# Cross-attention and quantised feed-forward on one Trainium2 core: the prologue in another order, the last stage in halves, and the product of value and output weights made before the main loop

### What does this kernel compute?

```
q = ln(x) @ Wq;  k = context @ Wk;  v = context @ Wv        # per head
x = x + softmax(q k^T / 8) v @ Wout + bout
xq = fake_quant(ln(x));  g = xq @ wq(w_gate)^T;  u = xq @ wq(w_up)^T
x = x + fake_quant(silu(g) * u) @ wq(w_down)^T              # 352 inner columns
```

### Which lines change?

- **Loads.** `wvT` and `wout` are issued right after piece 0 of the first context has landed, ahead of `load_ctxT(1)`; SP then waits for piece 2 before it issues `load_ctxT(1)` and the rest.
- **Prologue.** DVE copies piece 1 of `ctxT_hi` (POOL did) and runs the Newton step before its first maximum. POOL waits for the shift, copies piece 2 only, and subtracts in three pieces. PE has one filler less at the start, one less after the first half of `wqk`, two less ahead of the first maxima and three more before their piece 2. After two groups of maxima PE makes `wvo`, ACT copies it out (after `xn`), and PE waits for that before it transposes x, since both use the same PSUM banks. The maxima of group 2 come before `query(0)`; `query(5)` goes into step 0 of the loop; ACT copies head 3 before the row of maxima, head 5 and the first piece of the second context later than before. `wvo` leaves steps 22 and 23.
- **Tail.** The reciprocals of the last batch are taken once for both halves. The residual is added by PE, as a first matmul of the identity with `xb` into the projection's bank; DVE takes the statistics straight from PSUM and keeps `x1` later. The first gate product is made in halves, the first as soon as half of x is quantised; the tiles go in the order 0, 2, 1; DVE multiplies half of tile 2 (POOL did both) and collects the maxima in two extra columns of `hh`. ACT turns the middle tile of the quantised `hh` back to bfloat16 (DVE did).

```diff
             sp.wait_ge(first_ctxT_loaded[0], 16)
+            sp.dma_start(wvT[:, :, :], wvT_d).then_inc(s.vo_loaded, 16)
+            sp.dma_start(wout[:, :, :], wout_d).then_inc(s.vo_loaded, 16)
+            sp.wait_ge(first_ctxT_loaded[2], 16)
             load_ctxT(1)
             load_ctx(0)
             load_nat(0)
             load_ctx(1)
             load_nat(1)
-            sp.dma_start(wvT[:, :, :], wvT_d).then_inc(s.vo_loaded, 16)
-            sp.dma_start(wout[:, :, :], wout_d).then_inc(s.vo_loaded, 16)
...
-            for k in range(1, NM):
-                pool.wait_ge(first_ctxT_loaded[k], 16)
-                pool.tensor_copy(ctxT_hi[0][0:C, key_piece(k)], ctxT_in[0][:, key_piece(k)]).then_inc(s.ctxT0_rest_made, 1)
-                pool.wait_ge(s.ctxT0_rest_made, k)
+            pool.wait_ge(s.shift_made, 1)
+            pool.wait_ge(first_ctxT_loaded[2], 16)
+            pool.tensor_copy(ctxT_hi[0][0:C, key_piece(2)], ctxT_in[0][:, key_piece(2)]).then_inc(s.ctxT0_rest_made, 1)
             pool.wait_ge(s.ctxT0_hi_made, 1)
-            pool.tensor_tensor(ctxT_lo[0][:, :], ctxT_in[0][:, :], ctxT_hi[0][0:C, :], ALU.subtract)\
-                .then_inc(s.first_ctxT_lo_made, 1)
+            pool.wait_ge(s.ctxT0_rest_made, 2)
+            for k in range(NM):
+                pool.tensor_tensor(ctxT_lo[0][:, key_piece(k)], ctxT_in[0][:, key_piece(k)], ctxT_hi[0][0:C, key_piece(k)],
+                                   ALU.subtract).then_inc(s.first_ctxT_lo_made, 1)
...
+            act.wait_ge(s.wvo_made, 1)
+            for par in range(2):
+                act.activation(wvo[:, par, :, :], p_s[par][0:C, :].rearrange("p (j c) -> p j c", c=D), ACT.Copy)\
+                    .then_inc(s.wvo_copied, 1)
             act.wait_ge(s.xnT_made, 2)
...
             for h in range(3):
                 split_q(h)
-            ctxT1_hi(0)
+            split_q(3)
             row_copy(0, slice(0, 3 * GQ))
-            split_q(3)
             row_copy(1, slice(3 * GQ, HQ))
             split_q(4)
-            split_q(5)
+            ctxT1_hi(0)
...
+                if n == 0:
+                    split_q(5)
...
+            for k, cols in enumerate(HALVES):
+                act.wait_ge(s.gate_made, k + 1)
+                act.activation(silu[:, 0, cols], g0_banks[k][:, cols], ACT.Silu, scale=xscale[:, 0:1])\
+                    .then_inc(s.silu_made, 1)
...
+            act.wait_ge(s.h8_made, 1)
+            act.activation(hq[:, 1, :], h8[:, 1, :], ACT.Copy).then_inc(s.h1_quantised, 1)
...
             dve.tensor_copy(ctxT_hi[0][0:C, key_piece(0)], ctxT_in[0][:, key_piece(0)]).then_inc(s.ctxT0_hi_made, 1)
+            dve.wait_ge(first_ctxT_loaded[1], 16)
+            dve.tensor_copy(ctxT_hi[0][0:C, key_piece(1)], ctxT_in[0][:, key_piece(1)]).then_inc(s.ctxT0_rest_made, 1)
...
             dve.wait_ge(s.ln_step, 3)
             dve.wait_ge(s.pow_made, 2)
-            first_chunk(0)
             newton(dve, rstd[:, 1:PAIRS], nt[:, 1:PAIRS], veps[:, 1:PAIRS], s.ln_step, 3)
             dve.scalar_tensor_tensor(nt[:, 1:PAIRS], mv[:, 1:PAIRS, 0], -1.0, rstd[:, 1:PAIRS], ALU.mult, ALU.mult)\
                 .then_inc(s.shift_made, 1)
-            first_chunk(1)
-            first_chunk(2)
+            for k in range(NM):
+                first_chunk(k)
...
-                invert(*halves[0])
-                rows(*halves[0])
-                invert(*halves[1])
-                scale(*halves[0])
-                rows(*halves[1])
-                scale(*halves[1])
+                invert()
+                for half in halves:
+                    rows(*half)
+                    scale(*half)
...
             normalise_last()
-            for step in range(4):
-                residual(PAIRS - 1, step, last=True)
-
+
+            dve.wait_ge(s.projected, PAIRS)
+            dve.bn_stats(stats2[:, :], p_x[0:TOK, 0:D]).then_inc(s.ln2_step, 1)
+            dve.wait_ge(s.ln2_step, 4 * PAIRS - 3)
+            dve.bn_aggr(mv2[:, :], stats2[:, :]).then_inc(s.ln2_step, 1)
             dve.wait_ge(s.ln2_step, 4 * PAIRS - 2)
-            dve.tensor_scalar(x1_now[:, :], x1_now[:, :], mv2[:, 0:1], None, ALU.subtract).then_inc(s.xmax_step, 1)
+            dve.tensor_scalar(veps2[:, :], mv2[:, 1:2], EPS, None, ALU.add).then_inc(s.veps2_made, 1)
+            dve.tensor_scalar(x1_now[:, :], p_x[0:TOK, 0:D], mv2[:, 0:1], None, ALU.subtract).then_inc(s.xmax_step, 1)
...
+            dve.tensor_copy(x1[:, PAIRS - 1, :], p_x[0:TOK, 0:D]).then_inc(s.x1_kept, 1)
...
+            multiply(0, own, 1, 1)
+            multiply(0, others, 2, 1)
+            multiply(2, own, 3, 2)
+            dve.wait_ge(s.h_made, 2)
             largest(0, 0)
...
+            multiply(1, slice(0, ALLTOK), 4, 3)
+            dve.wait_ge(s.h_made, 3)
+            dve.wait_ge(s.last_h_made, 1)
+            largest(1, 2)
+            dve.wait_ge(s.h_made, 4)
+            dve.wait_ge(s.h_step, 2)
+            dve.reduce_max(hmax1[:, :], hh[:, 1, :], AX.X, apply_absolute_value=True).then_inc(s.hmax_ready, 1)
...
-            busy(7, p_x)
+            busy(6, p_x)
...
                     last.then_inc(s.wqk_made, 1)
-                    if j == 1:
-                        busy(1, p_x)
...
                     if g == 0:
+                        if k == 2:
+                            busy(3, p_nb[1])
                         wait_ctxT_hi(pe, 0, k)
...
+                pe.wait_ge(s.x1_made, p)
+                pe.matmul(p_x[0:TOK, 0:D], ident[0:TOK, 0:TOK], xb[:, p, :], start=True, stop=False)
                 for h in range(H):
...
                 pe.wait_ge(s.vo_loaded, 32)
-                pe.wait_ge(s.attn_made, 1)
                 for j in range(HP):
-                    for k, bank in enumerate((p_o[0], p_x)):
+                    for k, bank in enumerate(p_s):
...
-            busy(2, p_nb[1])
             first_max_chunks(0)
             first_max_chunks(1)
             pe.wait_ge(s.first_q_full_made, 3)
+            weights_vo()
+            pe.wait_ge(s.wvo_copied, 2)
             for p in range(1, PAIRS):
                 pe.wait_ge(s.xn_made, p)
                 last = pe.transpose(p_s[1][:, (p - 1) * TOK:p * TOK], xn[:, p, :], ident[0:TOK, 0:TOK])
             last.then_inc(s.xnT_made, 1)
+            first_max_chunks(2)
             query(0)
-            first_max_chunks(2)
             query(1)
             first_max_chunks(3)
             query(2)
             query(3)
-            query(4)
             for g in range(G - 1):
+                if g == 0:
+                    pe.wait_ge(s.first_max_made, G - 1)
                 last = row(g)
             last.then_inc(s.row_made, 1)
-            query(5)
+            query(4)
...
-                if b == 0 and t in (1, 2):
+                if b == 0 and t < 3:
                     query(5 + t)
-                if b == 1 and t == T - 2:
-                    weights_vo()
...
+            for k, cols in enumerate(HALVES):
+                pe.wait_ge(s.x_quantised, k + 1)
+                pe.matmul(g0_banks[k][:, cols], wgT[:, 0:128], xq[:, cols], start=True, stop=True).then_inc(s.gate_made, 1)
+            up(0)
+            gate(2)
+            for k in (1, 0):
+                last = pe.matmul(u2_banks[k][0:96, HALVES[k]], wuT[:, 256:F], xq[:, HALVES[k]], start=True, stop=True)
+            last.then_inc(s.up_made, 1)
+            gate(1)
+            up(1)
```

More of the change, by code:

```diff
@@ L359, in _ @@
             pool.wait_ge(s.up2_made, 1)
-            for cols in HALVES:
-                pool.tensor_tensor(hh[0:96, 2, cols], silu[0:96, 2, cols], up2[:, cols], ALU.mult)\
-                    .then_inc(s.last_h_made, 1)
+            pool.tensor_tensor(hh[0:96, 2, HALVES[1]], silu[0:96, 2, HALVES[1]], up2[:, HALVES[1]], ALU.mult)\
+                .then_inc(s.last_h_made, 1)
         @block.scalar
@@ L449, in _ @@
                     split_q(5 + t)
[L450 to L454, removed]
                 if b == 1 and t == 2:
@@ L639, in columns, with invert @@
                     dve.transpose(den_t[:, cols], p_o[1][C:128, cols]).then_inc(step[k], 1)
-                def invert(k, cols, blocks, heads):
-                    dve.wait_ge(step[k], 1)
+                def invert():
+                    for k in range(2):
+                        dve.wait_ge(step[k], 1)
                     for r in range(0, C, 32):
-                        dve.reciprocal(inv_t[r:r + 32, blocks],
-                                       den_t[:, cols].rearrange("p (k j) -> p k j", j=32)[:, :, 0]).then_inc(step[k], 1)
+                        dve.reciprocal(inv_t[r:r + 32, :], den_t[:, :].rearrange("p (k j) -> p k j", j=32)[:, :, 0])\
+                            .then_inc(step[0], 1)
                 def rows(k, cols, blocks, heads):
-                    dve.wait_ge(step[k], 4)
+                    dve.wait_ge(step[0], 4)
                     dve.transpose(inv[:, cols], inv_t[:, blocks].unsqueeze(2).to_broadcast([C, n_blocks, 32]))\
```

(34 more changed lines are left out.)

83 lines of the change are left out of this document (34 added, 49 removed).

### What does the profiler show before the change?

The page is one execution under the profiler, slowest core; times in us unless marked ns, Lnnn a source line. Parts: engine busy times, 40 slices in busy tenths (PEclk is TensorE's granted clock), DMA queues, the critical chain, the costliest instruction groups (busy, mean ns, idle before and its releaser), DMA issues.

```text
span 194.9 us, 2766 instructions
## 1 busy us (share of the span) xinstructions
PE 183.9 (94%) x883; PEld 142.8 (73%) x883; DVE 152.1 (78%) x323; ACT 123.3 (63%) x257; POOL 128.3 (66%) x112
## 2 busy tenths in 40 slices
PE   8918999999999999999999999999999999998883
PEld 3704557888888889888888888888888888876431
DVE  2495657889996898499899967998999618996574
ACT  3513489767787778477876857687767476763331
POOL 6582438979989586569667595979585868740120
PEclk9975699999999999999999999999999999999999
DMA  5737701104211510151043004300000000000001
GB/s 149 231 123 211 202 35 48 55 2 118 100 22 43 170 25 0 21 176 43 0 120 113 10 2 115 113 12 0 0 20 0 3 2 0 0 0 5 0 0 47
DMA packets 10262, 11.39 MB, mean 58 GB/s; under 512 B 6080, under 2 KB 8448, under 8 KB 10248
## 3 DMA queue, kind: packets, MB, share of 16 engines
q1 hardware_dynamic: 9816, 10.90, 19.7%
q10 hardware_dynamic: 432, 0.31, 0.5%
HBM read 10.97 MB, written 0.23 MB: 57 GB/s over the span
## 4 chain that ended last, share of the span: by engine, by line
PE 81%; DVE 13%; ACT 2%; issue 1%; POOL 1%; POOLq 0%; DVEq 0%; ACTq 0%
PE p_m L901 10%; PE p_sw L917 10%; PE p_sw L922 9%; PE p_sw L918 9%; PE p_n L947 7%; PE p_n L952 7%; PE p_n L949 7%; PE p_n L940 5%; PE p_n L958 3%; DVE w L715 3%; PE p_sw L1002 2%; PE p_n L848 2%; DVE nt L1116 1%; PE p_n L966 1%; ACT silu L499 1%
## 5 line engine op out<-in xcount | busy, mean ns | idle before, releaser
L328 POOL TENSOR_TENSOR e_lo<-e_full,e_hi 125x448 fp32r<-125x448 f32 x80 | 105.7, 1332 | 34.9 <-ACT e_full L464 33.9
L598 DVE TENSOR_REDUCE chunk_max<-p_m 112x1 f32<-112x500 f32 x84 | 56.0, 672 | 16.6 <-PE p_m L901 15.8
L462 ACT ACTIVATE e_hi<-p_sw 125x448 fp32r<-125x448 f32 x80 | 43.6, 545 | 32.0 <-PE p_sw L922 31.6
L464 ACT ACTIVATE e_full<-p_sw 125x448 f32<-125x448 f32 x80 | 43.2, 540 | 0.0
L917 PE MATMUL p_sw<-q_hi,ctxT_lo 96*125 96x448 f32 x96 | 41.1, 428 | 0.0
L922 PE MATMUL p_sw<-q_hi,ctxT_hi 97*125 97x448 f32 x96 | 35.4, 369 | 0.0
L918 PE MATMUL p_sw<-q_lo,ctxT_hi 96*125 96x448 f32 x96 | 35.1, 366 | 0.0
L901 PE MATMUL p_m<-ctxT_hi,q_hi 96*112 96x500 f32 x84 | 32.4, 392 | 0.1
L947 PE MATMUL p_n<-e_hi,ctx_hi 125*128 125x448 f32 x80 | 29.5, 368 | 0.0
L952 PE MATMUL p_n<-e_lo,ctx_hi 125*128 125x448 f32 x80 | 29.3, 366 | 0.0
L949 PE MATMUL p_n<-e_hi,ctx_lo 125*96 125x448 f32 x80 | 29.1, 364 | 0.0
(11 more groups left out here) (210 smaller groups left out, 225.8 us busy)
## 6 DMA issues: line engine op xcount, KB each, us to landing
ctxT_in<-ctxT_d SPq DMA_DIRECT2D x7, 562.5 KB, 4.5
ctx_in<-ctx_d SPq DMA_DIRECT2D x8, 468.8 KB
ctx_nat<-ctx_d SPq DMA_DIRECT2D x8, 93.8 KB
ctxT_in<-ctxT_d SPq DMA_DIRECT2D x3, 187.5 KB, 2.8
q_hi<-maxima SPq DMA_DIRECT2D x28, 0.4 KB, 1.9
wqT<-wqT_d SPq DMA_DIRECT2D x2, 128.0 KB, 2.6
wout<-wout_d SPq DMA_DIRECT2D x1, 256.0 KB, 9.0
wkT<-wkT_d ACTq DMA_DIRECT2D x2, 96.0 KB, 2.3
```

The source lines that it names most:

```text
L328: pool.tensor_tensor(e_lo[:, k, :], e_full[:, k, :], e_hi[:, k, :], ALU.subtract)\
L462: act.activation(e_hi[:, k, :], p_s[n % 2][0:KT, 0:HQ], ACT.Exp, scale=SCALE)\
L464: act.activation(e_full[:, k, :], p_s[n % 2][0:KT, 0:HQ], ACT.Exp, scale=SCALE)\
L598: dve.reduce_max(chunk_max[:, c // NM, c % NM:c % NM + 1], p_mb[c % NM][0:GQ, 0:MC], AX.X)\
```

### How fast was the old version?

| | us |
|---|---|
| median of 3 runs (lowest, highest) | 197.0 (195.57, 197.77) |
| the profiled execution, its own time | 196.75 |
| its span, first to last instruction | 194.9 |
| busy in the span: PE, DVE, POOL, ACT | 183.9, 152.1, 128.3, 123.3 |
| mean granted TensorE clock, share of full | 0.974 |

### What was predicted before the run?

PE bounds the main loop and waits in the prologue for DVE's late shift. Prologue 7.1, loop 1.05 and tail 1.75 sum to 9.9 us off 196.75, called 186.8; own range 185.2 to 188.2, to 191.8 with the clock's case.

### What happened to the run time?

The kernel now needs 4.4% less time.

The changed kernel takes 188.12 us, median of 4 runs (187.92 to 190.91), beside 196.82 for the kernel before (4 runs, 195.57 to 197.77): ratio 0.956, 95% interval 0.949 to 0.963. In the rows PE is the engine of the matrix products, DVE, ACT and POOL are the vector, scalar and general engines, and SP issues the transfers.

What follows compares the result with a forecast made beforehand.

Steps and rivals of the forecast that it cites:

- the shift: Prologue: Newton step runs right after POOL's power, with POOL's subtraction kept behind it; shift at 8.5 instead of 13.9 us.
- The landing and the product: Prologue: wvT and wout land at 10 us; product matmuls 1.05, ACT's copies 1.08 to 12.4, transposes at full clock.
- The slower rival: Prologue: PE stands still for wvT and wout; 202.6 us if landing at 21.9, 196.4 at 15.8; chance 0.03 each.
- From there ACT's list sets the pace: Prologue after the first query: ACT's copies 4.8 us plus 0.4 for waits on PE; first exponential at 19.6.
- (a): Tail: one set of reciprocals, 0.76, for two of 0.59; about 0.35 us gained with a handoff.
- (b): Tail: the residual's add goes to PE and runs before attn is ready; 0.3 us gained.
- (c): Tail: first gate product starts half a cast earlier on half the columns; 0.3 us gained, bounds 0 and 0.6.
- (d): Tail: new order of last products and maxima takes 3.7 us instead of 4.2; 0.5 counted, bounds -0.4 and 1.0.
- (e): Tail: one of three casts of 0.38 moves from DVE to ACT; 0.3 us gained, bounds -0.2 and 0.4.
- The rule against it: Prologue: DVE's copy of piece 1 and POOL's power run one after the other; shift 0.4 us later, sum 187.2.
- No clock fall: Rival in the prologue: PE's short idle times still drop the clock, first exponential at 24, time 191.2 us; chance 0.21.
- The loads: Rival: the load stream ends 3 us later, ACT stands 1.5 us in step 5, time 188.3 us; chance 0.12.

Runs made afterwards that it cites:

- experiment 1: Kernel before with only the early shift (DVE copies piece 1, Newton step first, POOL waits, subtraction in three): 189.06 us, ratio 0.964.
- experiment 2: Changed kernel with the loads of wvT and wout back at their old place, without SP's wait for piece 2: 203.88 us, ratio 1.040.
- experiment 4: Changed kernel with the product wvo in the prologue but behind the transposes, in other PSUM banks: 188.77 us; second set 188.46 us.
- experiment 3: Changed kernel with the product wvo back in loop steps 22 and 23, loads still early: 189.79 us; second set 187.82 us.
- Experiment 7: Kernel before with all of the changed tail alone: 195.53 us beside 197.1, ratio 0.993.
- Experiment 6: Changed kernel with POOL's copy of the third piece waiting for DVE's copy of the second instead of the shift: 189.38 us, ratio 0.952.
- 5 (fillers put back): Kernel with the product behind the transposes, with the four PE fillers put back that the change took out: 190.61 us.

### Why the prediction came out right, and where its terms were off

186.8 was forecast, 188.1 measured, within the range of 185.2 to 191.8 and on the side that had 0.94. The profiled runs differ by 8.8 where the sum said 9.9: the prologue gave 6.73 for 7.1, the loop 1.15 for 1.05, the tail 0.92 for 1.75.

**What bounds it, and the shift: right.** The stall ended as its reading of the earlier trace rows said: shift at 8.34 (8.5 forecast), clock at 1.00 from 12 to 23 us; experiment 1 shows that this edit alone gives 7 of the 8.7. As the reason for the late shift the prediction names only the meeting with POOL's subtraction, but the order counts too: of the 5.6 us by which the shift comes earlier, 2.3 are the earlier start of the Newton step (7.59 for 9.86) and 3.3 its shorter way to the shift.

**The landing and the product: right.** Landing 9.5 (10 forecast), matmuls 1.12 from 10.19, copies 1.08 to 12.44, the transposes half as long as in the earlier trace rows. The slower rival's mechanism holds as well: with the load landing at 23.3 experiment 2 is 4% slower; 202.6 had been worked out for 21.9. What the sum did not ask is whether the product stands well there: by experiment 4 it took 1.97 us of the prologue.

**"From there ACT's list sets the pace": the step that failed in the prologue.** The first exponential came at 20.22, not 19.6. The first query's copy starts at 14.53, close to the forecast's 14.4; the loss lies behind it. PE is busy in each microsecond from 13 to 22, and ACT waits for it again, 0.35 for the third query and 0.67 for the last row, where the sum had 0.4 for all such waits. The five queries, two groups of maxima and the rows do not fit beside ACT's copies; PE's list is the pace. Experiments 3 and 4 show it from the other side: what is taken from PE's list, or from its wait for `wvo`, moves the first exponential. That the prologue as a whole came so near its term is in part luck: the query that moved cost 0.17 up to step 3 instead of 0.44.

**The main loop: right.** 1.15 for 1.05.

**The tail: 0.92 for 1.75.** By its letters, from the marks: (a) 0.19 for 0.35, `attn`'s first half starting 2.06 instead of 2.25 us after the normalisation; (b) 0.33 for 0.3; (c) about 0.27 for 0.3; (d) nothing for 0.5; (e) about 0.2 for 0.3. The step that failed is (d), and in it the size of a term: I put DVE's last three instructions at 1.6 us behind ACT's fifth. ACT was done at 178.00, near the time that the sum gives it (2.17 us for its five, 2.1 forecast). DVE came to the last product at 178.13, and the three take 1.92 to the end, so that the whole is 4.22 instead of 3.7. DVE had no gap since 176.39, yet its list made it late by 0.13 at most; the third product that it took over is not what ate the gain. Experiment 7 repeats the 0.92 by itself.

**The rule against it.** The copy of piece 1 did fall into POOL's power instruction (6.90 within 6.48 to 7.49). The copy took its usual 0.42 and the power 1.01 instead of 0.90. In experiments 1 and 6 the copy lies inside it as well, and there the power takes 0.91 and 0.89: no price of the meeting shows, let alone 0.4. The Trainium skill, "SBUF — State Buffer", section "SBUF: two separate sides", lets one of the two block for the whole instruction of the other, where DVE is in its two-port mode or reads two operands in SBUF beside a POOL instruction that reads SBUF. Experiment 6 agrees with that sentence for DVE's two-operand instructions beside POOL's copy and subtraction; for DVE's copy beside POOL's power no run here shows it.

**The rivals.** No clock fall: PE's two short gaps, of which the longer is 1.18 us, left it at 1.00. The rival was no empty one: in experiment 7 PE stood for 1.15 us and soon after for 0.63 (busy 0.81, 0.05, 0.88 and 0.42 of the microseconds from 13 to 17), and the clock was at its lower level, 0.50, from 17 to 20 us. The loads did not bound the changed kernel (ACT's use of the third context at 28.06 has no wait), but experiment 3 has one run in which they hold up the loop.

### What carries over to other kernels?

A short instruction that stands late, beside a long one of another engine, can be worth far more than its own time: here one of 0.16 us took 2.6, PE stood for 4.4 us and then went at half its clock, and another order gave 7 us. Where work is put into a gap, put it behind the thing that the gap's engine owes the others, and check which engine's list is the pace afterwards: by the busy share of each microsecond, not by adding one engine's copies. Price the new place as well as the old one: here, by single profiled runs, the product cost more in the prologue than it had cost in the loop. In a tail, take the last instructions one by one at the length that rows of their shape show; three put at 1.6 us took 1.92, and most of a gain of 0.5 was gone.

### What did the runs show of the hardware that I had not expected?

PE's first products can go at half pace while the clock column shows 1.00, as it does throughout the prologue of both runs below. The timelines of two executions of the kernel of experiment 4, the first of 189.31 us and the other of 186.59:

```profile
10.56 1.50 PE L858 MATMUL p_n<-filler 128*128 128x512 bf16 x3
...
12.14 0.84 PE L895 MATMUL p_n<-ctxT_hi,q_hi 96*112 96x500 f32 x3
```

```profile
8.00 0.83 PE L858 MATMUL p_n<-filler 128*128 128x512 bf16 x3
```

Three fillers take 1.50 or 0.83. The full pace came near 12 us in the first and by 5 in the other; the first exponential is at 21.65 in the first and at 18.89 in the other. With the old order the wait for the shift stands behind these matmuls and takes up the difference: in experiment 7 two fillers still take 1.06 at 10.36, and the first exponential is at 26.00, no later than before. With the early shift the half pace lasts past 10 us in the profiled runs of experiments 2, 3 (first set), 4 (second set), 5 (fillers put back) and 6; the other long runs were not profiled. Long runs were three of four with more fillers, four of six with fewer, and six of twelve in experiment 4, so nothing shows that fillers decide it. What does stays open.
